# Unused matmuls at the start, other load and first-batch orders, centring on ScalarE, unscaled weight values and a regrouped end in a gated attention and FFN kernel

**Trace summary.** The page is one execution under the profiler, slowest core; times in us unless marked ns, Lnnn a source line. Parts: engine busy times, 40 slices in busy tenths (PEclk is TensorE's granted clock), DMA queues, the critical chain, the costliest instruction groups (busy, mean ns, idle before and its releaser), DMA issues. The chain is left out here.

```text
span 1309.7 us, 19079 instructions
## 1 busy us (share of the span) xinstructions
PE 1262.4 (96%) x5969; PEld 558.6 (43%) x5969; DVE 1104.3 (84%) x1862; ACT 1000.4 (76%) x1766; POOL 779.5 (60%) x1098
## 2 busy tenths in 40 slices
PE   1999999999999999999999999999999999999995
PEld 0344444444444444444444444444444444444442
DVE  6687888979889798888979889897988979888786
ACT  4896777868778687877868777786877868777785
POOL 3342856748476573856748476574847648475563
PEclk9999999999999999999999999999999999999998
DMA  9424142240524314142240434315152341424212
GB/s 208 82 55 101 41 131 48 55 115 19 129 47 95 83 28 129 37 129 48 64 113 19 120 48 110 68 37 128 29 129 47 76 102 27 113 47 104 47 47 81
DMA packets 227858, 102.63 MB, mean 78 GB/s; under 512 B 202015, under 2 KB 202538, under 8 KB 227758
## 3 DMA queue, kind: packets, MB, share of 16 engines
q1 hardware_dynamic: 224158, 100.34, 33.3%
q10 hardware_dynamic: 3600, 1.08, 0.5%
HBM read 36.24 MB, written 16.78 MB: 40 GB/s over the span
## 5 line engine op out<-in xcount | busy, mean ns | idle before, releaser
L466 PE MATMUL ring<-x,w_all 128*128 128x512 f16 x2816 | 736.6, 381 | 11.0 <-DMA x<-x_parts 5.9
L1478 DVE TENSOR_SCALAR ring<-ring,ratio 128x512 f32<-128x512 f32 x516 | 387.4, 754 | 111.0 <-PE ring L466 101.4
L970 ACT ACTIVATE ring<-ring,ratio 128x512 f32<-128x512 f32 x528 | 347.3, 660 | 91.1 <-PE ring L466 84.8
L466 PEld LDWEIGHTS ring<-x,w_all 128*128 128x128 f16 x2816 | 260.4, 98 | 361.5 <-ACT ring L970 48.7
L1001 ACT ACTIVATE y<-y,ratio_d 128x512 f32<-128x512 f32 x480 | 304.2, 662 | 31.9 <-PE y L489 31.1
L1903 POOL CAST h_hi<-h 128x512 f16<-128x512 f32 x175 | 118.6, 678 | 272.0 <-DVE h L1501 272.0
L488 PE MATMUL y<-h_hi,w_all 128*128 128x512 f16 x704 | 266.8, 379 | 0.5 <-DVE h_lo L1611 0.5
L489 PE MATMUL y<-h_lo,w_all 128*128 128x512 f16 x704 | 266.8, 379 | 0.0
L1905 POOL TENSOR_TENSOR h_lo<-h,h_hi 128x512 f16<-128x512 f32 x175 | 225.1, 1286 | 14.0
L553 PE MATMUL aux<-wo,x 128*128 128x512 f16 x768 | 186.2, 379 | 0.0
L1487 DVE SCALAR_TENSOR_TENSOR th<-th,ring 128x512 f32<-128x512 f32 x176 | 119.8, 681 | 37.3 <-ACT th L990 37.3
(11 more groups left out here) (136 smaller groups left out, 1294.8 us busy)
## 6 DMA issues: line engine op xcount, KB each, us to landing
xn<-in_L_attn_x_dram SPq DMA_DIRECT2D x16, 1024.0 KB, 5.9
out_dram<-fin SPq DMA_DIRECT2D x64, 256.0 KB, 2.4
fin<-in_L_attn_x_dram SPq DMA_DIRECT2D x60, 256.0 KB, 3.0
xn<-in_L_attn_x_dram SPq DMA_DIRECT2D x4, 256.0 KB, 3.4
att<-in_L_attn_Wo_dram SPq DMA_DIRECT2D x1, 1024.0 KB, 8.7
x<-x_parts SPq DMA_TRANSPOSE x64, 3.2
pt<-p_parts SPq DMA_TRANSPOSE x64, 2.8
y_turn<-y_planes SPq DMA_TRANSPOSE x60, 3.1
```

What stands on the lines that cost most here:

```text
L466: last = nc.tensor.matmul(bank[:, :], w_all[:, column, k, :], x16[:, parity, part, k % KT, :], start=(k % KT == 0 and part == 0), stop=(pa ...
L970: nc.scalar.activation(bank[:, :], bank[:, :], ACT.Copy, scale=ratio[:, G % STEPS, k:k + 1])\
L1478: nc.vector.tensor_scalar(bank[:, :], bank[:, :], ratio[:, n, k:k + 1], None, ALU.mult)\
```

**Starting point.**

- median of 3 runs: 1310.73 us (1310.73 to 1311.33)
- profiled execution: 1311.55 us, span 1309.7 us
- TensorE (PE) matmul busy: 1262.4 us, 96%
- VectorE (DVE) busy: 1104.3 us, 84%
- ScalarE (ACT) busy: 1000.4 us, 76%
- GpSimd (POOL) busy: 779.5 us, 60%
- mean granted TensorE clock: 0.996 of full speed

**Reference program.**

```python
xn = layernorm(x)                                   # x: 16 batches x 512 tokens x 512, fp32
state, action = xn @ Ws, xn @ Wa                    # 512 x 64 each
q = (state @ action.T) / 8, causal
s = softmax(q) @ xn @ Wo.T + bo
w_gu   = fp4_values(gate_up_packed) * scales        # 2816 x 512, one scale for each 128 inputs
w_down = fp4_values(down_packed) * scales           # 512 x 1408
gate, up = split(xn @ w_gu.T)                       # 512 x 1408 each
y = (silu(gate) * up) @ w_down.T
g = silu(y / sqrt(mean(y * y) + 1e-6))
out = x + s * g
```

**Patch.** The change does the following things together.

- At the start of its list TensorE makes 36 matmuls (`busy_work`) whose results nothing reads.
- The SyncE queue loads the rest of the packed weights right behind x; Ws and Wa are loaded from ScalarE's queue, and Wo later. Only the first 16 words of each row of the packed down weights are loaded ahead of the rest.
- In the first batch ScalarE centres x (`center`, which writes mean minus x), and the factor -1024 times the reciprocal deviation is applied as the two parts are made, in place of a `norm` on VectorE.
- `scale_values` falls away: the values keep their small power of two, and three constants take the factor 16384.
- The end takes the mean square and its power for two tiles at a time (`rms_pair`), delays every `tanh_y` until its `half_y`, and has VectorE do all four last additions.
- The lists of all engines are put in another order, in the first batch, the later ones and the end.

```diff
+        d_gu0, d_down0 = sem("d_gu0"), sem("d_down0")
@@ sync
             for t in range(TT):
                 sp.dma_start(xn[:, t, :], x_v[0][:, t, :]).then_inc(x_first[t], 16)
-            for n, w in enumerate((Ws, Wa)):
+            for t in range(2):
                 for q in range(4):
...
+                    sp.dma_start(words_at(q, 1, STEPS, t), gu_words[q][:, t * STEPS + 1:(t + 1) * STEPS, :]).then_inc(d_gu, 16)
+            sp.dma_start(raw_words[:, :, 16:DWORDS], d_words[:, :, 16:DWORDS]).then_inc(d_down, 16)
...
                 if is_first(b):
-                    turn_w(0)
                     turn_x(0, 0)
-                    load_next()
                     turn_x(0, 1)
                     turn_x(0, 2)
                     turn_x(0, 3)
+                    turn_w(0)
+                    load_wo()
                     turn_w(1)
                     turn_w(2)
+                    turn_w(4)
+                    turn_w(3)
+                    load_next()
                     turn_wo(0)
@@ tensor
+            def busy_work(n):
+                for _ in range(n):
+                    nc.tensor.matmul(y[0][:, :], ident16[:, :], a_lo[:, :], start=True, stop=True)
...
                 if is_first(b):
-                    scale_top()
-                    scale_spread()
-                    weight_sums()
+                    busy_work(36)
                     gate(0, 0)
                     gate(0, 1)
-                    gate(1, 0)
+                    scale_top()
                     up(0, 0)
                     gate(0, 2)
+                    up(0, 1)
+                    gate(1, 0)
+                    gate(0, 3)
+                    scale_spread()
+                    up(0, 2)
+                    weight_sums()
+                    up(0, 3)
+                    up(1, 0)
...
@@ tensor, later batches (first lines)
-                down(-2, 0)
-                down(-2, 1)
                 gate(0, 0)
                 gate(-1, 3)
+                down(-2, 0)
                 up(-1, 2)
+                down(-2, 1)
                 aux_half(0, 0)
                 gate(0, 1)
+                up(-1, 3)
                 up(0, 0)
...
@@ scalar
+            for t in range(2):
+                for q in range(4):
+                    act.dma_start(words_at(q, 0, 1, t), gu_words[q][:, t * STEPS:t * STEPS + 1, :]).then_inc(d_gu0, 16)
+            act.dma_start(raw_words[:, :, 0:16], d_words[:, :, 0:16]).then_inc(d_down0, 16)
+            act.wait_ge(const_made, 1)
+            nc.scalar.activation(junk[:, 0:TT], const[:, 0, :], ACT.Tanh).then_inc(table_ready, 1)
...
+            def center(t):
+                act.wait_ge(aggr_done, t + 1)
+                nc.scalar.activation(in_lanes(xq[:, t, :]), by_lanes(xn[:, t, :]), ACT.Identity, bias=mv[:, t, 0:1],
+                                     scale=-1.0).then_inc(xn_done, 1)
...
-                nc.scalar.activation(x_parts[:, t, 0, :], xq[:, t, :], ACT.Copy, scale=XSCALE).then_inc(xhi_done, 1)
-
-            def scale_values(c):
...
-                nc.scalar.activation(own, own, ACT.Copy, scale=VALUE).then_inc(value_scaled, 1)
+                if is_first(B):
+                    act.wait_ge(rstd_done, t + 1)
+                    factor = minus_rstd[:, t:t + 1]
+                else:
+                    factor = XSCALE
+                nc.scalar.activation(x_parts[:, t, 0, :], xq[:, t, :], ACT.Copy, scale=factor).then_inc(xhi_done, 1)
...
                 if is_first(b):
+                    center(0)
                     x_high(0, 0)
+                    center(1)
                     x_high(0, 1)
-                    square_wsa()
-                    scale_values(0)
+                    center(2)
+                    center(3)
                     x_high(0, 2)
                     x_high(0, 3)
+                    load_scores()
...
@@ scalar, end
+                    square_y(2)
+                    square_y(3)
                     tanh_y(0)
-                    square_y(2)
                     tanh_y(1)
-                    square_y(3)
                     tanh_y(2)
                     tanh_y(3)
@@ vector, first batch
                     bn(0, 0)
+                    first_stats(0)
+                    bn(0, 1)
+                    first_stats(1)
+                    bn(0, 2)
+                    first_stats(2)
+                    x_low(0, 0)
+                    bn(0, 3)
+                    first_stats(3)
+                    x_low(0, 1)
                     scale_prep()
...
+                    x_low(0, 2)
                     keep_words(0)
...
+                    x_low(0, 3)
                     chunk_values(0)
                     keep_words(1)
-                    norm(0, 2)
-                    norm(0, 3)
                     chunk_values(1)
...
@@ vector, end
                     half_y(0)
-                    gated_y(0)
                     half_y(1)
                     half_y(2)
+                    gated_y(0)
+                    half_y(3)
+                    add_y(0)
                     gated_y(1)
                     gated_y(2)
-                    half_y(3)
                     gated_y(3)
+                    add_y(1)
                     add_y(2)
                     add_y(3)
@@ gpsimd
                 nc.gpsimd.tensor_tensor(rstd[:, t:t + 1], vare[:, t:t + 1], const[:, 0, t:t + 1], ALU.pow)\
-                    .then_inc(rstd_done, 1)
+                    .then_inc(rstd_link, 1)
+                pool.wait_ge(rstd_link, t + 1)
+                nc.gpsimd.tensor_tensor(minus_rstd[:, t:t + 1], rstd[:, t:t + 1], const[:, len(CONSTS) - 1, t:t + 1],
+                                        ALU.mult).then_inc(rstd_done, 1)
...
+                def rms_pair(j):
+
+                    k = 4 * (b - 1) + 2 * j
+                    c = slice(2 * j, 2 * j + 2)
+                    pool.wait_ge(sq_done, k + 2)
+                    nc.gpsimd.tensor_tensor(msq[:, 0, c], ssq[:, c], const[:, 2, 0:2], ALU.mult).then_inc(msq_done, 1)
...
+                    nc.gpsimd.tensor_tensor(r2[:, c], msq[:, 1, c], const[:, 0, 0:2], ALU.pow).then_inc(r2_done, 2)
...
                 if not work:
-                    rms(0)
-                    rms(1)
-                    rms(2)
-                    rms(3)
-                    add_y(0)
-                    add_y(1)
+                    rms_pair(0)
+                    rms_pair(1)
                     return
```

More of the change, by code:

```diff
@@ L279, in store @@
                 def store(t):
-                    if not work and t >= 2:
-                        sp.wait_ge(add_last, t - 1)
+                    if not work:
+                        sp.wait_ge(add_last, t + 1)
                     else:
@@ L609, in iteration @@
                     aux_half(0, 1)
-                    gate(2, 0)
+                    up(1, 3)
+                    gate(2, 1)
+                    up(2, 0)
+                    gate(3, 0)
                     down(0, 0)
                     down(0, 1)
-                    up(1, 3)
-                    up(2, 0)
                     down(0, 2)
-                    gate(2, 1)
+                    down(0, 3)
                     aux_half(1, 0)
@@ L619, in iteration @@
                     gate(2, 2)
+                    gate(3, 1)
+                    down(1, 0)
                     up(2, 1)
-                    down(0, 3)
                     gate(2, 3)
@@ L625, in iteration @@
                     up(2, 2)
-                    down(1, 0)
+                    gate(3, 2)
+                    up(3, 0)
                     down(1, 1)
-                    gate(3, 0)
-                    up(3, 0)
                     aux_half(3, 0)
+                    up(2, 3)
+                    up(3, 1)
+                    gate(3, 3)
                     down(1, 2)
-                    down(1, 3)
-                    up(2, 3)
-                    gate(3, 1)
                     aux_half(4, 0)
@@ L636, in iteration @@
                     aux_half(4, 1)
-                    gate(3, 2)
+                    up(3, 2)
                     gate(4, 0)
+                    down(1, 3)
+                    up(4, 0)
+                    up(3, 3)
                     down(2, 0)
-                    gate(3, 3)
-                    aux_half(5, 0)
[L642 to L657, removed]
+                    gate(4, 1)
+                    up(4, 1)
+                    gate(5, 0)
+                    down(2, 1)
+                    gate(4, 2)
+                    down(2, 2)
@@ L658, in iteration @@
+                    aux_half(5, 0)
                     down(2, 3)
                     down(3, 0)
+                    down(3, 1)
+                    gate(4, 3)
+                    gate(5, 1)
+                    up(4, 2)
+                    aux_half(6, 0)
+                    aux_half(6, 1)
+                    up(5, 0)
                     gate(5, 2)
                     up(4, 3)
-                    down(3, 1)
+                    down(3, 2)
                     up(5, 1)
```

(241 more changed lines are left out.)

426 lines of the change are left out of this document (178 added, 248 removed).

**Outcome.** The edit hardly moved the run time (+0.20%).

The changed kernel takes 1312.96 us (median of 12 runs, 1311.25 to 1316.08); the kernel before took 1310.45 us beside it (median of 12, 1308.93 to 1311.74). The ratio is 1.0020, with a 95% interval of 1.0011 to 1.0028: slower by 0.2%, where 12.5 us less had been forecast. The profiled execution took 1311.41 us with a span of 1309.3 us, the second fastest of the 12, while that of before (1311.55 us) was slower than ten of the 12 runs of its kernel.

A forecast was written before the change was run, and what follows sets the result against it. TensorE was taken as full between the first batch's start and the last one's end, leaving gains only at the ends: 1310.7 - 10.5 (start) - 2.0 (end) = 1298.2 us, between 1292.5 and 1304.5.

The forecast's parts named there:

- TensorE never rests between the two ends: Middle, first batch's start to last one's end: 376 matmuls in 80 us, left alone, so gains come only at the ends.
- the warning that a new order could make TensorE wait: Later batches: TensorE waits 1.2 us in each of 15, 18 us, kernel takes 1316 us; chance of slower 0.07.
- The first gate was to start near 20.5 us: Start: last low part of x at 15 us, gate 5.1 us later, 10.5 us sooner than 31.09 us.
- The start was to give 10.5 us: Start: gate 10.5 us sooner, about 1.5 us more from the clock, 1.5 us off for what follows the gate.
- About 1.5 us more were to come back: Start: 36 unused matmuls fill TensorE's idle time, 12 us at 0.33 us spacing; about 1.5 us if the clock stays up.
- The end was to give 2 us: End: VectorE's first product needs no tanh; twelve operations from 1296.6 us end near 1305.0 instead of 1307.06 us.

**Why the prediction was wrong.**

The main cause of the measured outcome is the new order of the later batches. It makes TensorE wait 0.6 us more in each of 15 batches, 9.4 us in the profile (the 356 products of a batch take 78.78 us in place of 78.19), and so takes away the 7.8 us of the start and most of the 2.0 us of the end. With the old order put back in the later batches alone, the changed kernel took 1304.95 us, 0.9959 of the kernel before; with the new order put into the later batches of the kernel before, and nothing else, that took 1321.54 us, 1.0095.

Point by point:

- The prediction took it that TensorE never rests between the two ends and that the change leaves those matmuls alone, so that it gains only at the ends. This held for the kernel before (376 matmuls in 80 us), and the warning that a new order could make TensorE wait was in the prediction, at 1.2 us a batch and 18 us. A slower kernel got 7 chances in 100, and the sum held nothing for that wait. That step failed: the wait came, at half of that size. With the measured 9.4 us in the sum, 1298.2 us become 1307.6 us, and with the measured gain of the start 1310.3 us. What could have been read beforehand: VectorE is busy for 84% of the span and ScalarE for 76%, every product step waits for a rescaling by one of them, and the lists of all five engines were permuted. A stretch in which TensorE shows no gap has next to nothing to gain from a new order, and can lose.
- The first gate was to start near 20.5 us (the terms given for it, 15 and 5.1 us, add up to 20.1). It started at 20.84 us, 10.25 us sooner, and the first half of the way is as named: VectorE starts the last low part of x at 14.37 us, ahead of all weight work but the small first masks, where it had been 25.28 us. The second half was another: turned x had landed at 19.10 us, 4.0 us behind the low part, and the gate waited last for the first turned weights, which SyncE turns behind x and which landed at 20.70 us. In the kernel before, x had been last (30.85 us) and the weights were there at 21.84 us. That the two differences nearly cancel is luck.
- The start was to give 10.5 us, with 1.5 us taken off because what follows the first gate is not ahead by as much as the gate. This term was too large: the start gave 7.8 us, since that lag is larger. The second turned weights landed at 26.86 us in place of 32.53, only 5.7 us sooner. The first 25 products took 14.9 us in place of 11.0 us, and what was lost there came back only in part (7.8 us ahead at product 400). In the stretch behind the first gate TensorE waits for the second weights (0.31 us) and five times for rescalings (0.31 to 1.26 us each), some of which stand behind ScalarE's work on Wo, and the clock is at 0.50 for part of it. How the loss divides among these stays open.
- About 1.5 us more were to come back if the 36 unused matmuls keep the clock up. They were to take 12 us at 0.33 us each; they took 10.4 us, 0.427 us apart at first and then 0.216 us. They did not keep the clock up: it rose to 1.00 at 9.50 us, TensorE was idle from 14.89 us, and the clock was at 0.50 again at 19.74 us, ahead of the first gate. Yet they are worth about 3 us: without them the kernel took 1.0044 of the kernel before, against 1.0020 with them, and in its profile the clock first rose at 45.15 us. With 64 unused matmuls, which reach to the first gate, the kernel took 1.0042.
- The end was to give 2 us, since VectorE's first product would no longer wait for a tanh. From the last matmul product to the end of the span it is 13.8 us in place of 15.8, and VectorE's first product waits 1.21 us where it had waited 3.09: as forecast.

The profiled execution of the changed kernel (span 1309.3 us) is even 0.4 us shorter than that of before (-7.8, +9.4 and -2.0 us); the medians are 2.5 us apart the other way. The 12 runs of the changed kernel spread over 4.8 us and have mean granted clocks between 0.990 and 0.994; the profile has 0.994. Two profiles with the same start and first batch (of the changed kernel, and of it with the old order in the later batches) had the clock at 0.50 for 10.24 and for 20.48 us after its first rise, and the 50th product 2.1 us apart. The three fastest of the 12 runs have a mean clock of 0.994 and the slowest has 0.990. That the spread of the timed runs comes from this is likely, and not shown.

How far the small waits can be traced is also known. The two largest of the new order were one product behind VectorE's low half of the action and one behind a rescaling that stood behind a slow `x_low` (VectorE's making of a low part of x for the next batch, 1.10 us in place of 0.68). Exchanging a pair of neighbours for each removed both waits and made the kernel slower still (1317.70 us, a batch of 79.10 us), because other products then waited, up to 0.38 us each. So the loss is not that of two places in the order; which of its many moves is needed for it stays open.

The Trainium skill bears on how this could go unseen: its page "Perfetto Trace Analysis", section "Identifying the Most-Contended Engine", says that the busy share of matmuls is not a good measure of how close a kernel is to its roofline, because pipelined matmuls look smaller in the trace. The trace agrees: the busy share rose from 96% to 98% and the kernel became slower, and without the unused matmuls, which are 10.4 of the 14.2 us that TensorE was busy longer, it was still 97% in a slower kernel.

**What to carry to other kernels.**

When one engine is full for 95% of the span, a change at the ends is worth what the trace says only if the full stretch keeps its order; judge a change that also permutes that stretch by the period of one steady iteration, counted in products, since a wait of up to 0.16 us hides behind overlapping records, a longer one shows only in part, and each is paid 15 times. Put such a change in as two, the ends and the steady order, and time each: here the ends alone were worth about 5 us and the steady order cost 8 to 12 us. Mending the largest single waits of a packed list by exchanging neighbours moved the waits here, and the period of the iteration tells whether it also shrank.

**What the runs showed of the hardware that was not expected.**

VectorE and GpSimd slow each other. In the changed kernel an `x_low` on VectorE (two inputs in SBUF) took 0.68 us as a rule and 1.10 us when it began 0.45 us after a cast on GpSimd; that cast took 1.00 us where others took 0.61, and the subtraction behind it 1.48 us in place of 1.16. The chain begins one step earlier: the long cast had itself begun 0.15 us behind a VectorE instruction with two inputs in SBUF (`gated`, L1586, 0.68 us). This stands in 14 batches. With two pairs of neighbours exchanged, a normalisation on VectorE took 1.59 us (0.73 us as a rule) beside a subtraction of 1.73 us on GpSimd. The Trainium skill's page "SBUF — State Buffer", section "SBUF: two separate sides", says that the two share a pair of ports, which whichever starts first, a GpSimd instruction or a VectorE one in certain modes or with two inputs in SBUF, holds to its end while the other blocks. The trace agrees in the first of these stretches: cast, `x_low` and subtraction each began while the one before it in this chain still ran on the other engine, and each ran long. In the second an `x_low` and the subtraction began within 0.03 us of each other, and of these two only the subtraction ran long; the normalisation, which began 0.63 us behind the subtraction, ran long again.

The clock can stay low for long under sparse work: with 64 unused matmuls it fell at 26.78 us, in an idle stretch of 2.83 us, and stayed at 0.50 (1.2 GHz) for 17.07 us, in which TensorE worked with waits of 0.5 to 0.9 us between; with 36 it was back after 6.83 us in one profile and after 10.24 us in another, and fell once more in each. The Trainium skill's page "TensorE: Matmul & The Clock Gate", section "What's actually happening", says that the number of slow matmuls at a kernel's start varies from run to run. The two profiles with one and the same start agree: of the 36 unused matmuls, 12 and 9 passed at the slow spacing (0.427 us) before it fell to 0.216 us.
